# Wide attention: exponentials added in pairs on VectorE ahead of the ones matmuls

### Which function is being tuned?

```python
q = apply_rotary(q, cos, sin) * DHEAD ** (-0.5)
k = apply_rotary(k, cos, sin)
kt = jnp.einsum('bhnd,hde->bhne', k, W_bilinear)
...
# scores q.kt, softmax over the keys, times v, output projection with Wo
```

### What does the change do?

VectorE adds, per unit, the exponentials of key tiles 0 and 1, and later those of tiles 2 and 3, both heads at once, into a new buffer in unused space. The ones matmuls no longer run with each key tile; they run on the two added tiles, the first after step 6 of the same unit and the second after step 1 of the next one. Two new signals order this.

```diff
+        sum_buf = v_aug[:, :, :, :].rearrange("p a b c -> p (a b c)")[:, 2 * T:4 * T].rearrange(
+            "p (s j n) -> p s j n", s=2, j=2)
...
@@ TensorE, values(u, kt)
                     for j in range(2):
                         r = slice(64 * j, 64 * j + 64)
-                        pe.matmul(bank[r, SUMS, :], ones128[:, r], exps[:, kt, j, :], start=(kt == 0),
-                                  stop=(kt == QT - 1))
-                    for j in range(2):
-                        r = slice(64 * j, 64 * j + 64)
                         ins = pe.matmul(bank[r, PVB, :], values_of(u)[:, b * QT + kt, r], exps[:, kt, j, :],
...
+                def sums(u, half):
+                    pe.wait_ge(*added.at(2 * u + half + 1))
+                    if half == 0 and u >= 1:
+                        pe.wait_ge(*res_copied.at(u))
+                    for j in range(2):
+                        r = slice(64 * j, 64 * j + 64)
+                        ins = pe.matmul(bank[r, SUMS, :], ones128[:, r], sum_buf[:, half, j, :], start=(half == 0),
+                                        stop=(half == 1))
+                    ins.then_inc(*sums_done.up())
...
                             values(*divmod(u * QT + n // 2 - 1, QT))
+                        if n == 1 and u >= 1:
+                            sums(u - 1, 1)
+                        if n == 6:
+                            sums(u, 0)
...
                 values(NU - 1, QT - 1)
+                sums(NU - 1, 1)
@@ ScalarE, exponentials(u, n) and copy_result(u)
                         act.wait_ge(*pv_done.at((u - 1) * QT + kt + 1))
+                        act.wait_ge(*added.at(2 * (u - 1) + kt // 2 + 1))
...
                     act.wait_ge(*pv_done.at((u + 1) * QT))
+                    act.wait_ge(*sums_done.at(2 * u + 2))
@@ VectorE
+                def add_up(u, half):
+                    dve.wait_ge(*exp_done.at(u * NG + 4 * half + 4))
+                    if u >= 1:
+                        dve.wait_ge(*sums_done.at(2 * u + half - 1))
+                    dve.tensor_tensor(sum_buf[:, half, :, :], exps[:, 2 * half, :, :], exps[:, 2 * half + 1, :, :],
+                                      ALU.add).then_inc(*added.up())
...
                     for n in range(NG):
+                        if n == 0 and u >= 1:
+                            add_up(u - 1, 1)
+                        if n == 4:
+                            add_up(u, 0)
                         if u + 1 < NU:
                             for i in MAXIMA_AT.get(n, ()):
                                 reduce_maxima(u + 1, i)
...
+                add_up(NU - 1, 1)
                 for q in range(QT):
                     invert(NU - 1, q)
```

More of the change, by code:

```diff
@@ L620, in wide_stage @@
         (proj_done, proj_read, cos_done, rot_done, hi_done, lo_done, m_clear, mx_done, mx_used, mp_done, mt_done,
-         m_ready, st_done, exp_done, pv_done, res_copied, att_done, inverted) = (signals(n) for n in (
+         m_ready, st_done, exp_done, pv_done, res_copied, att_done, inverted, added, sums_done) = (signals(n) for n in (
              "proj_done", "proj_read", "cos_done", "rot_done", "hi_done", "lo_done", "m_clear", "mx_done", "mx_used",
              "mp_done", "mt_done", "m_ready", "st_done", "exp_done", "pv_done", "res_copied", "att_done",
-             "inverted"))
+             "inverted", "added", "sums_done"))
         op_loaded = [[signals(f"op_loaded{s}{j}") for j in range(2)] for s in range(2)]
```

### Where does the old version spend its time?

How to read it: one execution, slowest core, us unless ns; L and a number is a source line. 1 busy time by engine, 2 the same in 40 slices (tenths; PEclk the granted TensorE clock), 3 DMA queues, 4 the chain that set the end, 5 groups by cost and what they waited for, 6 DMA issues and landing times. The chain is left out here.

```text
span 1897.9 us, 21581 instructions
## 1 busy us (share of the span) xinstructions
PE 1598.9 (84%) x7245; PEld 995.8 (52%) x7245; DVE 1209.1 (64%) x2558; ACT 914.6 (48%) x1633; POOL 429.1 (23%) x362
## 2 busy tenths in 40 slices
PE   4888699996999999987946996978798988699787
PEld 2443377772444444456833554866575755344443
DVE  4664699994566666646564555647786967666344
ACT  2566377782344444423322663335565756266422
POOL 2221233320000000003221322214243432322110
PEclk8899799997999999998766998778989989799879
DMA  6000111101222333300013000001010000300000
GB/s 203 17 1 1 67 34 45 34 1 34 67 67 67 76 77 78 70 1 4 1 45 67 1 1 7 1 15 64 12 45 23 23 1 1 67 1 1 1 1 11
DMA packets 28562, 63.13 MB, mean 33 GB/s; under 512 B 6667, under 2 KB 9125, under 8 KB 27941
## 3 DMA queue, kind: packets, MB, share of 16 engines
q1 hardware_dynamic: 28021, 60.59, 11.7%
q10 hardware_dynamic: 432, 1.18, 0.3%
HBM read 26.62 MB, written 0.52 MB: 14 GB/s over the span
## 5 line engine op out<-in xcount | busy, mean ns | idle before, releaser
L1132 DVE TENSOR_REDUCE neg_max<-bank 128x1 f32<-128x512 f32 (+3 forms) x384 | 216.0, 618 | 146.0 <-PE bank L1035 90.8
L1196 ACT ACTIVATE probs<-bank 128x512 f32<-128x512 f32 (+3 forms) x384 | 192.5, 544 | 119.8 <-PE bank L1066 76.8
L1710 PE MATMUL bank<-operands,KS 128*128 128x512 f32 x768 | 224.4, 402 | 12.8 <-DVE operands L1750 12.7
L1750 DVE TENSOR_TENSOR operands<-att_feat,operands 128x512 fp32r<-128x512 f32 x256 | 224.1, 875 | 0.5
L1760 DVE TENSOR_TENSOR att_feat<-att_feat,bank 128x512 f32<-128x512 f32 x256 | 175.2, 685 | 49.0 <-ACT att_feat L1734 39.2
L1693 PE MATMUL bank<-QM,KS 128*128 128x512 f32 x512 | 205.5, 405 | 0.0
L1035 PE MATMUL bank<-KS,QM 96*128 96x512 f32 (+3 forms) x384 | 163.4, 476 | 43.7 <-ACT KS L1186 36.7
L1018 POOL TENSOR_SCALAR KS<-att_feat,consts 96x512 fp32r<-96x512 f32 x72 | 111.3, 1560 | 297.5 <-PE bank L1066 153.0
L1710 PEld LDWEIGHTS bank<-operands,KS 128*128 128x128 f32 x768 | 140.4, 188 | 57.9 <-DVE operands L1750 29.1
L1066 PE MATMUL bank<-QM,KS 128*128 128x512 f32 (+3 forms) x384 | 148.9, 421 | 24.4 <-ACT QM L1177 22.1
L1722 ACT CAST operands<-att_feat 128x512 fp32r<-128x512 f32 x256 | 156.8, 613 | 9.7 <-DVE att_feat L1760 9.6
(11 more groups left out here) (300 smaller groups left out, 2850.1 us busy)
## 6 DMA issues: line engine op xcount, KB each, us to landing
probs<-in_experts SPq DMA_DIRECT2D x32, 512.0 KB, 3.4
KS<-operands SPq DMA_DIRECT2D x96, 128.0 KB, 2.4
att_feat<-operands SPq DMA_DIRECT2D x63, 128.0 KB, 3.1
sel<-operands SPq DMA_DIRECT2D x48, 128.0 KB, 2.4
QM<-operands SPq DMA_DIRECT2D x24, 128.0 KB, 2.4
gate_parts<-operands SPq DMA_DIRECT2D x24, 128.0 KB, 2.4
weights<-in_weights SPq DMA_DIRECT2D x1, 2560.0 KB, 16.5
weights<-in_weights SPq DMA_DIRECT2D x1, 1992.0 KB, 7.3
```

Source lines behind the costliest of these rows:

```text
L1132: ins = dve.tensor_reduce(o, bank[:, MX_BANKS[n % NX], 0:keys], X_AXIS, ALU.max, negate=True)
L1196: act.activation(probs[:, kt % 2, j, lo:S], bank[:, ST_BANKS[m % NS], lo:S], ACT.Exp, scale=scale).then_inc(*exp_done.up())
L1710: ins = pe.matmul(bank[:, 6 + hf, :], weight_part(n, w)[:, fs], h_part[:, m % 4, x, :].bitcast(F32R), start=False, stop=(n == first + expe ...
L1750: dve.tensor_tensor(h_part[:, i % 4, 1, :].bitcast(F32R), h_buf[:, i % 3, :], h_part[:, i % 4, 0, :], ALU.subtract).then_inc(*lo_ok.up())
```

### What were the times without the change?

| | before |
|---|---|
| median of 3 runs | 1899.14 us (1895.84 to 1900.28) |
| profiled execution, its own time | 1899.66 us |
| span of the profile | 1897.9 us |
| PE busy | 1598.9 us (84%) |
| DVE busy | 1209.1 us (64%) |
| ACT busy | 914.6 us (48%) |
| POOL busy | 429.1 us (23%) |
| mean granted TensorE clock | 0.904 of full speed |

### What was expected?

TensorE was taken to bound the wide stage. 13 normal units, each 1.15 - 0.91 = 0.24 us longer, add 3 us; first and last units save 4 us: -1 us, so 1898 us, range 1888 to 1906.

### Faster or slower?

Change in run time: +0.64%.

| | before | changed |
|---|---|---|
| median of 20 executions each | 1896.36 us (1889.04 to 1907.97) | 1910.81 us (1892.48 to 1928.51) |
| ratio | | 1.0064, 95% interval 1.004 to 1.0088 |
| profiled execution, its own time | 1899.66 us | 1892.48 us |
| span of the profile | 1897.9 us | 1890.7 us |
| mean granted clock in it | 0.904 | 0.904 |

The change makes the kernel slower by 0.64%, 12 us. The ratio leaves out three slow executions of the changed kernel, over 1.5% above its fastest, while the medians in the table are over all twenty and lie 14.4 us apart. The execution that was profiled is the fastest of the changed kernel, so its span is even shorter than that of before; only a comparison stage by stage can use it.

A forecast was written before the change was run, and what follows sets the result against it.

The forecast's parts named there:

- The second addition is free: At the start of a wide-stage unit, VectorE's addition of the second half falls into its idle 3.54 us, costing nothing.
- The first addition turns the first saving into waiting: Before the reduction, VectorE's addition delays the next maxima's weight load 1.15 us; the preceding group's saved 0.91 us becomes waiting.
- behind the load, up to the end of the unit, TensorE saves two ones groups and gains one: After the maxima's weight load, TensorE saves 0.91 us net per unit, making a normal unit 0.24 us longer.
- the first and last units save 4 us together: First unit lacks reciprocals, last two lack projections or maxima; VectorE is loose there, so together 4 us are saved.
- The alternative in the prediction: Further VectorE work on the path is pushed too: 0.7 us lost per unit, 1904 us; slower by over 0.2% had 0.27.

### Why was the prediction wrong?

The prediction was 1898 us (1888 to 1906), with a change of under 0.2% as the likeliest outcome; measured were 1910.8 us against 1896.4, slower by 0.64% (0.4% to 0.88%), or 12 us. Of these the wide stage takes 4.6 us, and most of the rest goes with a lower granted clock in other stages. The main cause is that VectorE's first addition of the exponentials stands ahead of a reduction that TensorE waits for. TensorE's matmul now waits 1.72 us there in every normal unit, and a unit takes 23.0 us instead of 22.5 although two of its four ones groups (the matmuls that sum one key tile) are gone. With only this addition moved behind the unit's reductions, and its ones matmuls to the end of the unit, the kernel took 1870.1 us, ratio 0.9866 (0.9822 to 0.991); with the addition cut to 8 columns in its place, 1884.0 us, ratio 0.9925 (0.9901 to 0.995). Both are faster than the kernel before, and neither has the lower mean clock (0.9018 and 0.9011, against 0.9009 before and 0.8967 with the change).

**The second addition is free: the traces bear it out.** It falls into VectorE's idle time at the start of a unit, of which 2.65 us are left, and TensorE waits nowhere for its result.

**The first addition turns the first saving into waiting: right in mechanism and near in size.** Forecast was a delay of 1.15 us for the next load of the maxima. From TensorE's matmuls for the unit's rotation to that load the traces show 722.92 - 711.93 = 10.99 us before and 727.13 - 715.09 = 12.04 us after: 1.05 us. With the addition cut to 8 columns a unit fell by just that, 1.05 us.

**That behind the load, up to the end of the unit, TensorE saves two ones groups and gains one, 0.91 us net: mis-sized, 0.50 us.** These are the starts of the rotation's matmuls, of the projection behind the load and of the turn of the maxima, before and then after:

```profile
711.93 1.13 PE L689 MATMUL bank<-q_feat,consts 128*128 128x512 f32 x2 [0.21 <-ACT q_feat L770]
723.50 1.02 PE L689 MATMUL bank<-k_feat,weights 128*128 128x512 f32 x2
730.25 0.63 PE L709 MATMUL bank<-consts,max_wide 128*66 128x128 f32 x4
...
715.09 1.13 PE L691 MATMUL bank<-q_feat,consts 128*128 128x512 f32 x2 [0.20 <-ACT q_feat L783]
727.71 1.02 PE L691 MATMUL bank<-k_feat,weights 128*128 128x512 f32 x2
733.96 0.63 PE L711 MATMUL bank<-consts,max_wide 128*66 128x128 f32 x4
```

From the projection to the turn it was 730.25 - 723.50 = 6.75 us and became 733.96 - 727.71 = 6.25 us. Ones and value groups side by side took 0.91 and 0.96 us. Apart, each holds TensorE for 1.0 us, and the scores or maxima ahead of the lone ones group and of the value group behind it hold it 0.1 us longer than they did. So a unit lost 0.54 us, not 0.24; over 13 units 7 us, not 3.

**That the first and last units save 4 us together: mis-sized, 2.5 us.** From turn to turn of the maxima the first unit gained 0.25 us (21.78 to 21.53) and the last but one 1.0 (17.84 to 16.84); from the last turn to the norm stage it is 1.3 us (31.44 to 30.17). With these two terms the sum is +4.5 us instead of -1; the traced stage, counted without the first unit, grew by 4.6 us. The alternative in the prediction, a loss of 0.7 us per unit and 1904 us, was close to that in size only: it put the loss down to further VectorE work that is pushed, and the list of TensorE's waits shows no second wait that grew.

**That the other stages keep their time was taken for granted, and is the larger miss.** The sum had no term for them. Over the comparable executions, 26 of the changed kernel and 75 of the one before, the means are 1908.9 and 1898.1 us, and the mean granted clocks 0.8967 and 0.9009. A straight line of time against clock through the executions of each kernel gives 1903.0 and 1899.5 us at 0.900: at equal clock the change costs 3.5 us, near the wide stage's own 4.6. The slopes are 17.6 and 15.7 us per 0.01 of clock, so I estimate that 0.0042 less clock make about 7 us, the greater part. Two traces of the changed kernel, 1890.7 and 1920.9 us long, show where one execution loses it against another: layer 2's projection with its self-attention went from 163.9 to 174.3 us at a clock of 0.87 and 0.81, and its cross-attention from 101.8 to 117.7 us at 0.82 and 0.69, with the same matmuls, while the wide stage stood at 1.00 in both. One trace of the kernel before has 162.9 and 112.3 us there, at 0.89 and 0.74. So the loss moves between executions of either kernel, and which stages lose more on average with the change is not shown.

The clock is not lost to the new gap on TensorE: six small matmuls that fill it left the mean clock at 0.8968. And it needs nothing of the change: the old kernel with useless VectorE additions that lengthen the stage by 4.8 us has ratio 1.0067 (1.0033 to 1.01), mean clock 0.8974, and in its trace 174.2 us in the same stage of layer 2. Delays of 3.4 and 6.7 us give ratios of 1.003 and 1.0033, at the old mean clock (0.9009 and 0.9016). That a longer wide stage alone can cost clock beside its own length is therefore shown by one of three delays. By which path it does so stays open, and so does whether 4.8 us really does more than 3.4 or 6.7, as the intervals of the three overlap.

The Trainium skill (TensorE: Matmul & The Clock Gate, Part 1, "What's actually happening") says that the slow clock is the default, that activity releases it, and that the number of slow matmuls varies from run to run. The traces agree: the granted clock is 0.50 or 1.00, and one stretch at half clock in layer 2's self-attention lasts 30.7 us in one execution of the changed kernel and 54.6 us in another. The same section says "the ramp penalty is <1% of a typical kernel span". Here the clock falls and rises in many stages, and two executions of one kernel lie 30.2 us apart, 1.6%, of which 26.3 us in two stages that ran at a lower clock; for this kernel the measurement decides.

### What carries over to other kernels?

Before work is moved from a bound engine to a loose one, ask which operation of the loose engine the bound one waits for next, and put the new work behind it: the same change cost 0.5 us per unit with the addition ahead of the reduction and saved 1.2 us with it behind. When a few matmuls are taken out of a dense stream, count what those left alone take, not the mean of the pair. And where TensorE's clock moves during a kernel, compare stages rather than spans, and test a small shift with a plain delay of the same length before putting the rest of the time down to the change.

### What did the runs show of the hardware?

- A plain delay of 4.8 us in one stage lengthened the kernel by 0.67%, some 13 us, at a mean granted clock of 0.8974 instead of 0.9009. In its trace layer 2's self-attention has a stretch of 54.6 us at half clock (1.2 GHz), as in the trace of the changed kernel that is 1920.9 us long; in the one of 1890.7 us the stretch is 30.7 us.
- With TensorE's matmul waiting 1.72 us in every 23 us unit, the clock stayed at 1.00 through the steady part of the stage (520 to 800 us) in both traces of the changed kernel.
- A group of two 128x512 fp32 matmuls with 64 columns of weights (four records) holds TensorE for 0.91 us in front of a like group and 1.0 us when it stands among others.
